# Value products of four attention units in one block every second round

### Which function is being tuned?

```python
q = apply_rope((x @ W_q).reshape(B, T, H, D), freqs)     # B=2, T=1024, H=32, D=64
a_s = jax.nn.softmax(jnp.einsum('bhtd,bhsd->bhts', q, kx) * scale, axis=-1)
out_s = jnp.einsum('bhts,bhsd->bhtd', a_s, vx)           # over all keys
logits = jnp.where(allowed[None, None], logits, -jnp.inf) # a window of 64 keys
a_w = jnp.nan_to_num(jax.nn.softmax(logits, axis=-1))
out_w = jnp.einsum('bhts,bhsd->bhtd', a_w, vx)
out = (stacked * gates[:, :, None, :, None]).sum(axis=3)  # with a compressed third part
```

### What does the change do?

`values` is called only in the rounds in which a group of four begins (u - LV divisible by 4), and then issues the products of all eight key chunks. Before, it issued four chunks there and the other four in the round that follows. The waits ahead of a group, the buffers and all other engines' programs are as they were; in the other rounds TensorE has scores and transposes alone.

```diff
                 def values(v):
 
-                    q, first = v // 4, v % 4 == 0
+                    q = v // 4
                     g, b, _ = stage(v)
-                    if first:
-                        pe.wait_ge(t_taken0, 4 * q + 4)
-                        for n in range(2):
-                            pe.wait_ge(t_taken1[n], 2 * q + 2)
-                        need(pe, taken, q)
-                    for cc in range(0 if first else 4, 4 if first else TJ):
+                    pe.wait_ge(t_taken0, 4 * q + 4)
+                    for n in range(2):
+                        pe.wait_ge(t_taken1[n], 2 * q + 2)
+                    need(pe, taken, q)
+                    for cc in range(TJ):
                         for h in range(2):
                             ins = pe.matmul(ps[D * h:D * h + D, 6, (q % 2) * 2 * P:(q % 2 + 1) * 2 * P],
                                             v_nat[b][:, cc, g], pt[q % 2][:, cc, h, :],
                                             start=(cc == 0), stop=(cc == TJ - 1), skip_group_check=True)
-                    if not first:
-                        ins.then_inc(pv_done, 1)
+                    ins.then_inc(pv_done, 1)
 
                 for r in range(NR + TAIL):
                     u = 2 * r
@@
-                    if live(u - LV):
+                    if (u - LV) % 4 == 0 and live(u - LV):
                         values(u - LV)
```

### Where does the old version spend its time?

One profiled execution on the slowest core, in us unless ns is written; L12 is line 12 of the kernel. 1 busy time (PEld: TensorE's weight loads), 2 busy tenths in 40 slices (PEclk: granted clock), 3 DMA queues, 4 the chain that ended last, 5 costly groups with the idle time before them and its releaser, 6 DMA issues. The chain is left out here.

```text
span 2163.7 us, 40276 instructions
## 1 busy us (share of the span) xinstructions
PE 2077.2 (96%) x14945; PEld 1535.4 (71%) x14945; DVE 1705.1 (79%) x2764; ACT 1428.2 (66%) x2490; POOL 1180.1 (55%) x1431
## 2 busy tenths in 40 slices
PE   5899998999968999999999999999999999999988
PEld 5788886877745777777777777777777777777667
DVE  8777776288848888888888888888888888888555
ACT  2343442333337888888888888888888888888543
POOL 1000003254426786877777878777778787777500
PEclk7899999999988999999999999999999999999999
DMA  4000008444441122212222121212121212121265
GB/s 122 1 1 1 0 1 170 109 159 175 183 177 40 55 66 65 70 61 68 67 61 69 58 72 61 69 60 75 52 78 50 80 55 75 55 75 51 89 217 177
DMA packets 118257, 171.60 MB, mean 79 GB/s; under 512 B 34096, under 2 KB 44720, under 8 KB 117936
## 3 DMA queue, kind: packets, MB, share of 16 engines
q1 hardware_dynamic: 101136, 150.16, 22.5%
q10 hardware_dynamic: 16928, 18.88, 2.8%
HBM read 111.25 MB, written 57.74 MB: 78 GB/s over the span
## 5 line engine op out<-in xcount | busy, mean ns | idle before, releaser
L1244 DVE TENSOR_REDUCE nmax<-ps 128x1 f32<-128x1024 f32 x512 | 624.2, 1219 | 201.0 <-PE ps L1124 201.0
L1195 ACT ACTIVATE pt<-ps 128x512 f32<-128x512 f32 x768 | 428.3, 596 | 199.3 <-PE ps L1135 199.2
L1150 PE MATMUL ps<-pt,v_nat 128*64 128x256 f32 x4096 | 498.3, 385 | 0.6 <-DVE o_t L1275 0.6
L1124 PE MATMUL ps<-k_hi,qa 64*128 64x512 f32 x2048 | 396.4, 423 | 23.6 <-POOL k_lo L1342 14.6
L1150 PEld LDWEIGHTS ps<-pt,v_nat 128*64 128x64 f32 x4096 | 271.8, 136 | 154.4 <-issue 43.8
L794 POOL TENSOR_TENSOR rope_ab<-rope_tu 128x1024 f32<-128x1024 f32 x40 | 95.7, 2396 | 439.4 <-DVE rope_tu L891 437.8
L1124 PEld LDWEIGHTS ps<-k_hi,qa 64*128 64x128 f32 x2048 | 195.7, 187 | 160.2 <-ACT prob_a L1187 43.7
L1187 ACT ACTIVATE prob_a<-ps,nmax 128x1024 f32<-128x1024 f32 x256 | 283.5, 1112 | 10.2 <-DVE wl L1247 9.7
L1187 ACT ACTIVATE prob_b<-ps,nmax 128x1024 f32<-128x1024 f32 x256 | 283.2, 1111 | 1.5 <-DVE wl L1247 0.2
L1135 PE MATMUL ps<-ident_sb,prob_b 128*128 128x128 f32 x2048 | 261.5, 279 | 0.0
L1135 PE MATMUL ps<-ident_sb,prob_a 128*128 128x128 f32 x2048 | 260.4, 279 | 0.8 <-ACT pt L1195 0.8
(11 more groups left out here) (147 smaller groups left out, 3496.5 us busy)
## 6 DMA issues: line engine op xcount, KB each, us to landing
qf<-q_scr SPq DMA_DIRECT2D x256, 128.0 KB, 2.8
q_scr<-rope_ab SPq DMA_DIRECT2D x32, 512.0 KB, 3.1
c_scr<-c_st ACTq DMA_DIRECT2D x32, 512.0 KB, 2.8
c_sb<-c_scr SPq DMA_DIRECT2D x64, 256.0 KB, 3.0
r_sb<-r_scr SPq DMA_DIRECT2D x128, 128.0 KB, 2.9
o_scr<-o_t SPq DMA_DIRECT2D x64, 256.0 KB, 2.0
o<-o_scr SPq DMA_DIRECT2D x64, 256.0 KB, 3.1
k_scr<-rope_ab SPq DMA_DIRECT2D x8, 512.0 KB, 7.5
```

What stands on the lines that cost most here:

```text
L1124: ins = pe.matmul(ps[:, 2 * (u % 2) + half, :], lhs, k_part[rows, b, :], start=(k < 2), stop=(k >= 4))
L1150: ins = pe.matmul(ps[D * h:D * h + D, 6, (q % 2) * 2 * P:(q % 2 + 1) * 2 * P], v_nat[b][:, cc, g], pt[q % 2][:, cc, h, :], start=(cc == 0) ...
L1195: act.activation(pt_view(v, half), t_view(v, half), ACT.Copy).then_inc(t_taken1[0] if half else t_taken0, 1)
L1244: dve.tensor_reduce(nmax[:, u % NU:u % NU + 1], src, X, ALU.max, negate=True).then_inc(max_done, 1)
```

### What were the times without the change?

| | |
|---|---|
| time, median of 3 runs | 2167.34 us (2165.01 to 2167.46) |
| the profiled execution's own time | 2165.47 us |
| its span | 2163.7 us |
| TensorE busy | 2077.2 us (96%) |
| VectorE busy | 1705.1 us (79%) |
| ScalarE busy | 1428.2 us (66%) |
| GpSimd busy | 1180.1 us (55%) |
| value products (L1150), 4096 | 498.3 us, 385 ns each |
| scores (L1124), 2048 with k_hi and 1024 with k_lo | 396.4 us and 205.2 us |
| transposes (L1135), 2048 of each buffer | 260.4 us and 261.5 us |

### Did it help?

The edit cost 5.1% of the run time.

| | before | after |
|---|---|---|
| time, median | 2167.39 us (4 runs) | 2278.94 us (2276.11 to 2279.81, 4 runs) |
| span of the profiled execution | 2163.7 us | 2276.9 us |
| TensorE busy in the span | 2077.2 us (96%) | 2106.0 us (92%) |
| idle before the scores' k_hi matmuls (L1124) | 23.6 us | 108.1 us |
| value products, busy (4096 matmuls) | 498.3 us | 470.3 us |

The ratio is 1.0513, with a 95% interval of 1.0500 to 1.0526: 112 us slower. The instructions are the same in number, 40276.

A forecast was written before the change was run, and what follows sets the result against it. The prediction took TensorE to bound the attention; a pair of 5.10 + about 0.1 + 0.8 + 1.93 + 3.59 = 11.5 us against 10.8, over 128 pairs, added 90 to 100 us: 2263 us, 8 times in 10 between 2225 and 2292.

The forecast's parts named there:

- TensorE bounds the attention: In the attention, TensorE was taken as the only limit, busy 400.00 of 400 us, so long rounds recover no wait.
- One entry into a value block is saved for each pair: In TensorE's value products, one idle weight load of 0.17 us fewer in two rounds, at best 22 us in all.
- The exponential of the short round's second unit holds its buffer: On ScalarE, it ends 5.10 us after the round's first score; TensorE wants the buffer at 4.3, waiting about 0.8 us.
- The sum: For a pair of rounds on TensorE, five terms add to 11.5 us where 10.8 stood.
- buffer free: Second unit's score buffer in the pair: released 5.10 us after the short round's first score.
- restart: TensorE starting again after its wait for the score buffer: about 0.1 us a pair.
- that unit's scores: Score matmuls of the long round's second unit on TensorE: 0.8 us a pair.
- transposes: TensorE's transposes in the long round, after the scores: 1.93 us a pair.
- whole value block: All value products of the long round on TensorE: 2 x 1.88 - 0.17 = 3.59 us a pair.
- a late bank of transposes: In every second short round, ScalarE's split of the queries may delay a bank of transposes by some 0.1 us.
- One wait was forecast: TensorE stops about 0.8 us into the next scores, at 4.3 us, for the second unit's buffer, about 0.8 us.
- The way to a faster kernel, 2145 us: Second unit's exponential 0.8 us earlier, or drift between rounds hiding it, leaves only saved entries: 2145 us; faster given 0.07.

### Why was the prediction right?

**Main cause.** The kernel became 112 us slower (2167.4 to 2278.9 us) because TensorE, now short of matmuls in every second round, has to wait for the two score buffers until ScalarE's exponentials are over, and cannot make that time up in the long round. In the kernel after, TensorE stands idle 23.3 of 400 us, and 23.2 us of that lie before the scores and end with an exponential; in the kernel before it is busy for all 400 us. Three runs show that the exponentials are the cause. With half of the keys left out of the exponential of the short round's second unit, the changed kernel took 2225.7 us, 53 less, while the kernel before did not move by it (2165.9 against 2166.0 us). With the value products of two of the eight key chunks left in the short round it took 2172.5 us, as nearly nothing waits then.

**TensorE bounds the attention, so the long round cannot make up a wait: right.** The kernel before had TensorE busy in 400.00 of 400 us. In the kernel after, the scores of the long round's second unit, its transposes and its value products take 0.89 + 2.05 + 3.60 us in the mean, where the same work took 0.79 + 1.99 + 2 x 1.88 us: only the 0.16 us of the next step are shorter.

**One entry into a value block is saved for each pair: right, and small.** The forecast was 3.59 us for the whole block of value products, and it takes 3.60 us where two halves took 1.88 each: 0.16 us a pair, about 20 us in all. This gain is there and is inside the 112 us of loss.

**The exponential of the short round's second unit holds its buffer until about 5.1 us into the pair of rounds: right.** It is over at 5.18 us in the mean in both kernels, and the scores of that buffer start at 5.24.

**The sum: mechanism right, size a little low.** The forecast pair was 11.5 us; the mean is 11.78:

```
                              forecast   measured
buffer free                      5.10      5.18
restart                          0.1       0.06
that unit's scores               0.8       0.89
transposes                       1.93      2.05
whole value block                3.59      3.60
```

No term was far off, and all but the restart were low. The transposes of the long round took 2.05 us, not 1.93, which had been read from the short round; the kernel before has 1.99 us for them in the long round (7.00 to 8.99), and the other 0.06 is the late bank of the next step. The unit of scores that starts on an engine that stood still takes 0.89 us, not 0.80. The 5.10 us came from one round of a kind whose window is shorter (128x128, not 128x192): such rounds, one in four, have 5.11 us in the kernel before and the others 5.20. The base was low as well, 10.80 us for a pair from one short round where the mean is 10.87, and that hid a part: the sum was 0.26 us low, and the loss of a pair 0.19 us low (11.52 - 10.80 = 0.72, measured 0.91). The forecast also counted 128 pairs, where 124 have scores behind them. So the likeliest time, 2263 us, was 16 us low, inside the range of 2225 to 2292 us.

**Some 0.1 us for a late bank of transposes in every second pair, as ScalarE splits the queries there: right.** In the changed kernel the waits of the transposes for ScalarE's copies come to 3.8 us in 400, in 17 of 34 pairs; in the kernel before it was 0.7 us. The transposes of the long round take 2.10 us in the pairs with a split and 1.99 in the others, so 0.06 us in the mean.

**One wait was forecast, and there are two.** The forecast had TensorE come to the second unit's buffer at 4.3 us and wait 0.8 us there. It stops first at about 3.6 us, for the first unit's exponential (until 4.03), and again for the second (4.83 to 5.24). The sum is not changed by it, since the second wait sets the end of both. But it caps what a faster second exponential can give: with half of that one left out, the changed kernel still lost 60 us against the kernel before (2225.7 and 2166.0 us).

**The way to a faster kernel, 2145 us, did not happen.** It needed the second exponential 0.8 us earlier in the short round, and it came at the same time to 0.01 us.

**Nor is it a cost of long blocks.** With the value products of six key chunks in the long round and two in the short the loss was 6 us, with seven and one 59, with eight and none 112 (the first two against 2166.0 us, the last against 2167.4): nothing much up to a threshold, then 53 or 54 us a chunk. A value chunk takes (3.60 - 0.17) / 8 = 0.43 us on TensorE, and 124 x 0.43 = 53 us. The 6 us of the first step are a pair of 10.93 in place of 10.87 us, most of it longer transposes in the long round (2.03 in place of 1.99 us).

A page bears on how to read it. The Trainium skill, in Perfetto Trace Analysis, section Optimization Strategy, says that the same gap repeating on the engine that should be saturated can mean too few buffers for the next tile. The trace agrees as far as it goes: the gap repeats in all 34 pairs of the stretch, on TensorE, before the buffer that is to be written. A third score buffer was not tried.

### What carries over to other kernels?

Work that an in-order engine does between two uses of a buffer is not only work: it is the cover for the other engines' chain on that buffer. Before such work is gathered into larger blocks, the time from filling a buffer to its release must be compared with the engine's work in the **shortest** round, not with the mean over rounds. Here a buffer is released 3.98 us (first unit) and 5.18 - 0.80 = 4.38 us (second unit) after its first matmul, and TensorE comes back to it one round later. The short round was 5.4 us before, 4.54 us with six chunks and two, 4.1 us with seven and one and would be about 3.5 us with all gathered: the loss was nothing, 6, 59 and 112 us. Keeping the short round above 4.38 us loses next to nothing, and the entry saved by gathering everything (0.16 us) can't pay for what the waits add (0.91 + 0.16 = 1.07 us a pair).

### What did the runs show of the hardware that was not expected?

With TensorE idle for 23.3 of 400 us, in two gaps of each pair, the granted clock stayed at 1.00 all through that stretch, and in both kernels from 680 to 2040 us, so none of the loss there is clock. And the second unit of scores takes 0.89 us from its start after a wait to the transposes, against 0.79 us (7.00 - 6.21) in the kernel before, where it follows the first unit at once. What the 0.1 us is was not isolated.
